# One ring of seven weight buffers, and block sums on GpSimd, in a fused attention and feed-forward kernel

### What does this kernel compute?

```python
x = x + _L0_attn_ref(_layernorm(x), W_q, W_k, W_v, W_g, W_o, log_decay)
x = x + _L0_ffn_ref(_layernorm(x), W1, b1, W2, b2)

def _layernorm(x, axis=-1, eps=1e-5):
    m = jnp.mean(x, axis=axis, keepdims=True)
    v = jnp.var(x, axis=axis, keepdims=True)
    return (x - m) / jnp.sqrt(v + eps)

def _L0_ffn_ref(x, W1, b1, W2, b2):       # x: (32, 2048, 1024), W1: (4096, 1024)
    h = jnp.einsum('bsd,fd->bsf', x, _ternary(W1)) + b1
    h = jax.nn.gelu(h, approximate=False)
    return jnp.einsum('bsf,df->bsd', h, _ternary(W2)) + b2
```

### What does the change do?

The two rings become one of seven buffers in the order of use: unit u goes to buffer u mod 7, and is loaded when the last user of unit u - 7 is done. The second unit of a pair is awaited only ahead of the fifth matmul. `fold` moves out of VectorE's function; for block 0 VectorE still runs it, and for the next blocks GpSimd does, between its DMA issues.

```diff
+        RING = 7
+        unit_1 = lambda g: 16 * (g // 8) + g % 8
+        unit_2 = lambda q, r: 16 * (q // 4) + 8 + 2 * (q % 4) + r
-            w1r = [sb2(f"w1r{j}", [128, 7, 4, 128], FP8) for j in range(3)]
-            w2r = [sb2(f"w2r{j}", [128, 7, 4, 128], FP8) for j in range(4)]
+            wur = [sb2(f"wur{j}", [128, 7, 4, 128], FP8) for j in range(RING)]
...
+            def fold(e, j, t, k):
+                n = 2 * (2 * j + t) + k
+                if k == 0:
+                    e.wait_ge(s_fx, 16 * (j + 1))
+                    if j >= 1 and t == 0:
+                        e.wait_ge(s_op, 8 * j)
+                    if 2 * j + t >= 1:
+                        e.wait_ge(s_fst, 2 * (2 * j + t))
+                    lo, hi = xb[:, 0:4, t * SUB:(t + 1) * SUB], xb[:, 4:8, t * SUB:(t + 1) * SUB]
+                else:
+                    e.wait_ge(s_fsq, 2 * (2 * j + t) + 2)
+                    lo, hi = fsq[:, 0:4, :], fsq[:, 4:8, :]
+                if n >= 1:
+                    e.wait_ge(s_ffold, n)
+                e.tensor_tensor(ff4[:], lo, hi, ALU.add).then_inc(s_ff4, 1)
+                e.wait_ge(s_ff4, 2 * n + 1)
+                e.tensor_tensor(ff4[:, 0:2, :], ff4[:, 0:2, :], ff4[:, 2:4, :], ALU.add).then_inc(s_ff4, 1)
+                e.wait_ge(s_ff4, 2 * n + 2)
+                e.tensor_tensor(ffold[k][:], ff4[:, 0, :], ff4[:, 1, :], ALU.add).then_inc(s_ffold, 1)
...
             def sync2(e):
+                def free(u):
+                    v, r = divmod(u, 16)
+                    if r < 8:
+                        e.wait_ge(s_f[4], 8 * v + r + 1)
+                    else:
+                        e.wait_ge(s_q[4], 4 * v + (r - 8) // 2 + 1)
+                for u in range(2 * nblk * 16):
+                    v, r = divmod(u, 16)
+                    p = v % 2
+                    if u >= RING:
+                        free(u - RING)
+                    src = p * 8 + r if r < 8 else 16 + 4 * ((r - 8) // 2) + 2 * p + (r - 8) % 2
+                    e.dma_start(flat(wur[u % RING]), unit_out(src)).then_inc(s_wu[u % RING], 16)
...
             def gpsimd2(e):
...
                     load_xr(b, 1)
                     if b + 1 < nblk:
                         load_x(b + 1)
+                        fold(e, b + 1, 0, 0)
+                        fold(e, b + 1, 0, 1)
                     load_xr(b, 2)
+                    if b + 1 < nblk:
+                        fold(e, b + 1, 1, 0)
                     load_xr(b, 3)
+                    if b + 1 < nblk:
+                        fold(e, b + 1, 1, 1)
...
             # f2, first product of a pair
-                            e.wait_ge(s_w2[(2 * q) % 4], 16 * (q // 2 + 1))
-                            e.wait_ge(s_w2[(2 * q + 1) % 4], 16 * (q // 2 + 1))
+                            u = unit_2(q, 0)
+                            e.wait_ge(s_wu[u % RING], 16 * (u // RING + 1))
...
                     for k in range(k0, k1):
+                        if P == 1 and k == 4:
+                            u = unit_2(q, 1)
+                            e.wait_ge(s_wu[u % RING], 16 * (u // RING + 1))
...
             # vector2
                 for t in (0, 1):
-                    fold(0, t, 0)
-                    fold(0, t, 1)
+                    fold(e, 0, t, 0)
+                    fold(e, 0, t, 1)
                     var(0, t)
...
-                            if nxt:
-                                fold(b + 1, 0, 0)
...
-                            if nxt:
-                                fold(b + 1, 0, 1)
...
-                                    fold(b + 1, 1, 0)
...
-                                if nxt and m == 2:
-                                    fold(b + 1, 1, 1)
```

More of the change, by code:

```diff
@@ L579, in build_core_program @@
         NQ = FC // 2
+        RING = 7
+        unit_1 = lambda g: 16 * (g // 8) + g % 8
+        unit_2 = lambda q, r: 16 * (q // 4) + 8 + 2 * (q % 4) + r
         s_fx = sem("s_fx")
         s_xr = [sem("s_xr0"), sem("s_xr1")]
-        s_w1 = [sem(f"s_w1_{j}") for j in range(3)]
-        s_w2 = [sem(f"s_w2_{j}") for j in range(4)]
+        s_wu = [sem(f"s_wu{j}") for j in range(RING)]
         s_out = [sem(f"s_out{m}") for m in range(4)]
@@ L657, in xr_t @@
                 return xr[m % 2][:, d, t * SUB:(t + 1) * SUB]
-            def sync2(e):
[L660 to L679, removed]
+            def fold(e, j, t, k):
[17 more added lines that the diff above has]
+                e.tensor_tensor(ffold[k][:], ff4[:, 0, :], ff4[:, 1, :], ALU.add).then_inc(s_ffold, 1)
@@ L730, in f1 @@
                     b, n = divmod(g, NQ)
-                    w = w1r[g % 3]
+                    u = unit_1(g)
+                    w = wur[u % RING]
                     if P == 1:
-                        e.wait_ge(s_w1[g % 3], 16 * (g // 3 + 1))
+                        e.wait_ge(s_wu[u % RING], 16 * (u // RING + 1))
                         if g >= 2:
@@ L787, in f2 @@
                             e.wait_ge(s_h, 8 * (q // 4) + k + 1)
-                        mm = e.matmul(bank[:], w2r[(2 * q + k // 4) % 4][:, OP[P], k % 4, :], hop[:, k, OP[P], :],
+                        mm = e.matmul(bank[:], wur[unit_2(q, k // 4) % RING][:, OP[P], k % 4, :], hop[:, k, OP[P], :],
                                       start=(P in (1, 2, 5) and k == 0), stop=(k == 7), skip_group_check=True)
@@ L969, in vector2 @@
             def vector2(e):
[L970 to L988, removed]
                 def var(j, t):
```

### What does the profiler show before the change?

The page is one execution under the profiler, slowest core; times in us unless marked ns, Lnnn a source line. Parts: engine busy times, 40 slices in busy tenths (PEclk is TensorE's granted clock), DMA queues, the critical chain, the costliest instruction groups (busy, mean ns, idle before and its releaser), DMA issues.

```text
span 2778.3 us, 40951 instructions; the slowest of 8 cores (2761.8 to 2778.3 us)
## 1 busy us (share of the span) xinstructions
PE 2572.7 (93%) x12486; PEld 1163.1 (42%) x12486; DVE 1661.4 (60%) x2188; ACT 1206.5 (43%) x1716; POOL 74.4 (3%) x113
## 2 busy tenths in 40 slices
PE   3999999999999981999999999999999999999998
PEld 1444444444444440444344444444444444444443
DVE  3354545677777736557557657557557557557543
ACT  2455553444554422642542542542542542542541
POOL 0000000000000000000000000000000000000000
PEclk9999999999999995999999999999999999999999
DMA  9644442456655313223323423423423323323332
GB/s 177 176 150 151 140 143 83 119 162 175 164 150 138 103 37 96 81 99 110 126 88 112 135 85 108 133 81 122 134 79 122 131 80 124 124 85 126 111 100 89
DMA packets 108257, 329.95 MB, mean 119 GB/s; under 512 B 8466, under 2 KB 25106, under 8 KB 99858
## 3 DMA queue, kind: packets, MB, share of 16 engines
q1 hardware_dynamic: 80706, 235.06, 26.0%
q0 software_dynamic: 27344, 92.28, 12.1%
HBM read 272.78 MB, written 65.01 MB: 122 GB/s over the span
## 4 chain that ended last, share of the span: by engine, by line
PE 44%; DVE 8%; DMA 5%; issue 3%; ACT 1%; DVEq 0%; SPq 0%; ACTq 0%; POOL 0%; POOLq 0%
PE fa L759 15%; PE ga L788 11%; PE fc L759 8%; PE gc L788 4%; PE fb L759 4%; PE gb L788 3%; DMA w1r<-wq 2%; DVE ff L984 2%; DMA w2r<-wq 2%; DVE acc L1116 1%; DVE ff L986 1%; DVE ff L1003 1%; DVE acc L1094 1%; ACT fsq L851 1%; DMA xb<-xmid 1%
## 5 line engine op out<-in xcount | busy, mean ns | idle before, releaser
L759 PE MATMUL fa<-xop,w1r 128*128 128x512 f16 x2048 | 493.7, 381 | 26.5 <-DMA w1r<-wq 19.1
L788 PE MATMUL ga<-hop,w2r 128*128 128x512 bf16 x2048 | 474.7, 380 | 43.7 <-DMA w2r<-wq 28.0
L788 PEld LDWEIGHTS ga<-hop,w2r 128*128 128x128 fp8e4 x2048 | 199.0, 98 | 293.6 <-issue 62.9
L759 PEld LDWEIGHTS fa<-xop,w1r 128*128 128x128 fp8e4 x2048 | 194.3, 98 | 282.1 <-issue 65.3
L759 PE MATMUL fc<-xop,w1r 128*128 128x512 f16 x1024 | 264.2, 380 | 16.6 <-DVE xop L1028 15.3
L788 PE MATMUL gc<-hop,w2r 128*128 128x512 bf16 x1024 | 241.9, 379 | 11.6 <-DVE acc L1116 6.3
L308 PE MATMUL pb<-xns,wgs 128*128 128x512 bf16 x1024 | 239.3, 379 | 0.0
L275 PE MATMUL pb<-xns,wa 128*128 128x512 bf16 x1024 | 225.3, 381 | 1.9 <-DVE inv L558 1.0
L335 PE MATMUL pb<-qs,wos 128*128 128x512 bf16 x1024 | 226.4, 379 | 0.2 <-DVE qs L535 0.2
L286 PE MATMUL pb<-wvs,xns 128*128 128x512 bf16 x1024 | 223.6, 379 | 0.0
L927 ACT COPY t<-fa 128x512 f32<-128x512 f32 x128 | 72.9, 569 | 327.7 <-PE fa L759 327.7
(11 more groups left out here) (118 smaller groups left out, 3189.6 us busy)
## 6 DMA issues: line engine op xcount, KB each, us to landing
prep<-wu_t SPq DMA_DIRECT2D x64, 1024.0 KB, 5.4
w1r<-wq SPq DMA_DIRECT2D x128, 448.0 KB, 4.5
w2r<-wq SPq DMA_DIRECT2D x128, 448.0 KB, 4.5
xf<-x_t SPq DMA_DIRECT2D x64, 512.0 KB, 4.6
out_t<-acc POOLq DMA_DIRECT2D x32, 1024.0 KB, 5.7
xmid<-xmo SPq DMA_DIRECT2D x16, 1024.0 KB, 7.8
xb<-xmid POOLq DMA_DIRECT2D x8, 2048.0 KB, 17.3
xr<-xmid POOLq DMA_DIRECT2D x32, 512.0 KB, 7.8
```

Source lines behind the costliest of these rows:

```text
L759: mm = e.matmul(bank[:], w[:, OP[P], kc, :], xop[:, OP[P], kc, :], start=(P in (1, 2, 5) and kc == 0), stop=(kc == 3), skip_group_check=True)
L788: mm = e.matmul(bank[:], w2r[(2 * q + k // 4) % 4][:, OP[P], k % 4, :], hop[:, k, OP[P], :], start=(P in (1, 2, 5) and k == 0), stop=(k == ...
```

### How fast was the old version?

| quantity | before |
|---|---|
| median of 3 runs (lowest to highest) | 2780.08 us (2777.17 to 2781.12) |
| profiled execution, time of the run | 2779.93 us |
| its span on the slowest core | 2778.3 us (cores: 2761.8 to 2778.3) |
| busy in the span: TensorE matmuls | 2572.7 us (93%) |
| VectorE | 1661.4 us (60%) |
| ScalarE | 1206.5 us (43%) |
| GpSimd | 74.4 us (3%), nearly all issuing of DMA |
| DMA, mean over the span | 119 GB/s |
| eight matmuls of 512 columns in the chain of waits, second half | 1.73 us |

### What happened to the run time?

Change in run time: -0.74%.

The changed kernel takes 2758.4 us (median; 2757.25 to 2767.32), where the kernel before took 2780.6 us beside it: a ratio of 0.9926, 95% interval 0.9901 to 0.9951. It is faster by some 22 us; 38 were forecast. Times and differences here are medians over executions in the faster of the two states in which this program runs; in the slower one the cores of a die are granted a lower clock. The profiled execution, at 2767.32 us, is the slowest of its four runs; its rows serve to show where the time goes.

What follows compares the result with a forecast made beforehand. The prediction took TensorE to bound the second half. Its terms, 42 + 5 - 6 = 41 us off, less about 3 us for collisions, gave 2742 us, range 2726 to 2768.

Steps and rivals of the forecast that it cites:

- Weights arrive in time: Second half, TensorE's weight waits: a single ring running up to six units ahead takes away 42 of 46.7 us.
- What GpSimd's sums relieve: Sums leaving VectorE: perhaps a quarter of TensorE's 14.9 us accumulation waits goes, with the waits for the sums: 5 us.
- Collisions of GpSimd with VectorE: Sums on GpSimd beside VectorE's work: collisions take about 3 us off the gain.
- GpSimd's speed: Sums on GpSimd: about twice VectorE's time, where 2.4 times its 4.2 us would cause no delay.
- The strongest way to a slower kernel: GpSimd takes 14 us per sum; statistics and residual load come late, 9 us for seven blocks, ending near 2800 us; slower 0.08.
- The start: Seven loads instead of three ahead of the first feature load: could cost up to 15 us, taken as 6.

### Why the time fell by 22 us, and not by 38

**The main cause.** The change is faster because TensorE no longer waits for weights: of 46.7 us of such waits in the slowest core's second half before, none is left. With the ring alone, the sums left on VectorE, the kernel takes 2750.4 us, where the kernel before takes 2779.9 us beside it. It gains no more than it does because GpSimd's first sum of a block runs in the first layer's stage and holds up VectorE there: with that one sum put back on VectorE the kernel takes 2731.0 us, 27 us less than the changed kernel's 2758.4.

**Weights arrive in time: right.** The prediction took 42 us away, since the ring runs up to six units (some 36 us) ahead of a feature load of 17 us, where the ring of three ran 12 us ahead. The trace before bears this out: in six blocks a unit for the first layer, loaded while the next block's features arrived, took 10.3 to 11.3 us to land, where the median is 4.5 us. After the change the waits went entirely. The ring and the later wait for the second unit of a pair were not tried apart.

**What the freed time meets: missing in the prediction.** The ring alone gave 29 us by the medians. Rows of the slowest cores account for it: 46.7 us of weight waits gone; waits for VectorE to empty `gc`, a PSUM tile of the second layer, up from 6.3 to 14.7 us; 2.5 us of a new wait of this kind; 0.8 us more for the sums (4.5 to 5.3); 5 us at the start: 30 us. VectorE had those sums before as well, but TensorE, held up by the weights, waited for an accumulation at most 1.2 us, where with the ring alone it waits 2.1 us. With the sums on GpSimd in both kernels the ring is worth more, 2795.0 against 2758.4 us. The clock changes this account little: it fell behind six of the seven waits of 2.1 us, but before the change it had fallen behind four of the longer waits for weights (a granted 0.63 to 0.66).

**What GpSimd's sums relieve: too small.** The prediction gave 5 us for taking the sums off VectorE, from the waits before. Once the weights are early, VectorE's sums make TensorE wait: moving three of the four to GpSimd takes the kernel from 2750.4 to 2731.0 us, 19 us. The 2.1 us wait of each block goes, and the lower clock behind six of the seven.

**Collisions of GpSimd with VectorE: the step that failed.** The prediction put it as "less about 3 us for collisions of GpSimd with VectorE". It gave no row for this figure, and what it read of the sums is from the second layer's stage, where they stood before. But GpSimd runs its first sum as soon as the features have landed, which is in the first layer's stage, where TensorE needs VectorE's `t` (the sums that empty its PSUM tiles) in every unit. There the sum of two tiles into `hop` (the second layer's inputs), which stands ahead of `t` on VectorE, went from 0.42 us to as much as 4.3 us, TensorE waited 28.6 us in the slowest core, up to 5.7 us at a time, and its granted clock fell to 0.50 behind such a wait. Where the prediction put 3 us, putting this one sum back gives 27 us. The same three additions, run for nothing in the kernel with that sum put back (2731.0 us), brought it to 2768.3 us; three fills in their place left it at 2730.6 us. This is what the Trainium skill says in "SBUF — State Buffer", section "Who interferes with whom": a VectorE instruction with two SBUF inputs contends with a GpSimd instruction that reads SBUF, not with one that only writes it. The traces agree on both counts, 4.3 us beside additions against 0.427 us beside fills, and also for VectorE's operations with one input in PSUM, which stay at 0.68 us. In the second layer's stage `acc<-acc,xr`, the adding of the residual from SBUF, is lengthened too, to as much as 4.4 us, but there TensorE's waits for its PSUM tile `ga` fell (14.9 us before, 10.2 after) and those for `gc` hardly changed (6.3 and 6.9).

**GpSimd's speed: right.** The strongest way to a slower kernel was a sum of 14 us on GpSimd. It takes 8.2 us: 4.05 us for the first addition, 2.62 and 1.52 us for the others, where VectorE takes 2.28, 1.23 and 0.69 us. That is the factor of about two that the Trainium skill gives in "GPSIMD Engine Reference", section "Performance versus the Vector engine". The sums came early enough; a sum in good time was harmful by what it blocked.

**The start: right in the delay, its price open.** The prediction took 6 us for seven loads, instead of three, issued ahead of the first features. These land after 18.6 us instead of 13.1 us (means of the cores), and after 13.9 us when four loads are held back; that kernel took 2755.6 us, 3 us less than the changed one, which the intervals do not separate.

**Both parts together.** The sums alone, with the old rings, made the kernel slower: 2795.0 us, a ratio of 1.0050 (1.0032 to 1.0068). Beside the new ring the four sums cost 8 us as well (2758.4 against 2750.4). So the change is one part that gains some 29 us, three sums that gain 19 us more on top of it, and a fourth that gives 27 us of that back. That the time still came out within the forecast range is in part luck: the ring brought 29 us where 36 were forecast with the start counted in, and the relief, 14 us too small in the sum, made up for more than half of the 24 us by which the collisions were too small.

How the 27 us divide is only known for the two profiled executions, whose slowest cores lie 37.8 us apart. From 1180 us on TensorE waits 54.8 us in the changed kernel and 33.6 us with the first sum put back: 21 us. The rest is about what the clock can explain: in stretches of 4 us up to 2720 us the changed kernel's clock is below full speed in 17, which adds up to at most 18.8 us lost, and the other's in none.

What stays open: why the three additions run for nothing cost 38 us, where the real first sum cost 27, was not tried. VectorE's own sum is then run as well, and in the profiled cores TensorE waits longer both for `t` (32.6 us against 28.6) and for VectorE to empty `ga` (15.1 against 10.2).

### What carries over to other kernels?

Before work goes to GpSimd, look up what VectorE does at the time when GpSimd will run it, not where the work stood before: if VectorE's operations there read two SBUF tiles and TensorE waits for them in every step, each can be stretched to about the length of a GpSimd instruction that reads SBUF (0.42 us became up to 4.3 us here); a stage where VectorE reads PSUM (0.68 us beside the same additions) or has slack bears it. When the trace shows two engines late at one place, price the second wait as if the first were gone: here taking the sums off VectorE, estimated at 5 us from the rows before, was worth 19 us for three of the four once the weights were early.

### What did the runs show of the hardware?

- A blocked VectorE operation shows as a long busy time, not as idle time with a releaser: 3.68 us for one whose usual time is 0.42 us. The list of minimum, median and maximum of a tile's instructions finds it (424 ns median, 4304 ns maximum), the mean hardly does.
- A single wait of TensorE of 2.1 us in the middle of dense work was followed by matmuls at about half pace (eight in 3.15 us instead of 1.73) and a stretch with a granted clock of 0.67; of seven such waits in that kernel's profiled core, six were followed by a lower clock and one was not.
